# Score and mask products of causal attention as four 32-column matmuls, 128-column ones in the last six sixteenths of a batch, and an earlier shift transfer in step 1

## The chip, the core and the metric

The kernel runs on one core of one Trainium2 chip. The metric is the device time of one execution in microseconds (us). Three runs of the kernel before gave a median of 1259.95 us (1257.97 to 1264.47).

## What is computed

One gated cross-attention block and one mixture-of-experts block, with 8 batches, 512 rows, 256 channels, 16 heads of width 16, and 512 context keys ahead of the 512 own keys. The heart of it is

```python
q = x @ Wq                                   # x is layer-normalised
k, v = split(concat(mem, x) @ Wkv)           # 512 + 512 keys
dots = einsum('bhid,bhjd->bhij', q, k) * scale
mask = j_idx > i_idx + mem_len               # causal within the own keys
attn = softmax(where(mask, -inf, dots))
out = einsum('bhij,bhjd->bhid', attn, v) @ Wout + bout
x = x + tanh(g_xattn) * out
# then: layer norm, a gate that picks one of 8 experts by argmax, gelu(x w1 + b1) w2 + b2
x = x + tanh(g_ffn) * expert(x) * score
```

## The kernel before

The program has three parts. `project` computes queries, keys and values (queries and keys as bf16 parts, six of which are stacked so that one product over 96 rows has the precision wanted). `attend` is the attention with the router of the experts behind it, one batch after the other. `experts` runs the experts over sorted rows.

The change lies in `attend`. The first batch and the last stand in the program in full; the six between them are one loop body (`iterate`). A batch has four steps (q = 0 to 3), one for each four heads, and a step has 16 sixteenths (u = 0 to 15), four groups g of four heads h. In a sixteenth TensorE does:

- key scores (`key_scores`, L1087): keys on the PSUM partitions, queries along the columns, for one head and the key blocks of the group. Groups 0 and 1 have two products of 512 columns, group 2 has 512 and 384, group 3 has 256 and 128 in one bank. ScalarE takes the exponential of each bank (L1032). A ring of three banks `psS` lies between them.
- row scores (`row_products`, L115 to L117) of a later step, queries on the partitions: 512 columns, then 128 to 512, then the mask, which is a product of the identity with a 128-column mask added in PSUM. VectorE takes the maximum of the row (L122), which is needed as the softmax's shift. A ring of two `psA` pairs lies between them.
- values (`values`, L1099): an fp32 product with 32 output columns for each of the four heads of a step. The four heads' results lie at PSUM partitions 0, 32, 64 and 96 of `psO`. These products stand behind sixteenths 1, 5, 7, 9, 11, 13 and 15 of each step, and they use the exponentials of the group before.
- behind sixteenth 11 the maxima of the next step are transposed (`shift_rows`, L1077, 8 output columns). ScalarE copies them (L1043), and SyncE sends them into the stacked queries (`send_shift`, L637). The next step's first key score waits for that transfer.
- in some sixteenths a piece of the router of the batch before (`TAIL_ROW`, `TAIL_COL`): the output projection (L1109, in steps 1 and 2), transposes (L1117), the reduced rows (L1125, 16 output columns), logits (L1133) and ranks (L1146).

Every engine works through its instructions in the written order, and they meet at semaphores. SyncE issues nearly all transfers of `attend`: in each step the next stack of queries and keys (`load_stack`, 12 transfers, L151), the values (L157), `repack` of the step before (8 transfers, L644 and L645), in steps 0 and 1 one of w2 (L689), and the shift. The transfers of step 0 also hold the sums' way to DRAM and back (`collect`, `spread`, L650 to L659).

The scores have 128 output columns and the values, transposed maxima and reduced rows have 32, 8 and 16.

Of the kernel before, what the change touches and what calls it, by code (L numbers as in the profile page):

```python
# [13 lines left out]
P = 128  # L14
B, T, D = 8, 512, 256
TM = 512
KEYS = TM + T
HEADS, DH = 16, 16
QUADS = 4
HQ = HEADS // QUADS  # L20
# [13 lines left out]
SROWS = TERMS * DH  # L34
MROWS = 2 * HQ
# [72 lines left out]
    return w // 16, w // NB % HQ, w % NB  # L108


def row_products(pe, c, ar, ps, q, h, i):

    nk = TM + (i + 1) * P
    mine = ar.qs[q][0:SROWS, h, i * P:(i + 1) * P]
    pe.matmul(ps[:, 0:TM], mine, ar.ks[q][0:SROWS, h, 0:TM], start=True, stop=True)  # L115
    pe.matmul(ps[:, TM:nk], mine, ar.ks[q][0:SROWS, h, TM:nk], start=True, stop=False)  # L116
    return pe.matmul(ps[:, nk - P:nk], c["identb"][:], c["mask_q"][:], start=False, stop=True)  # L117


def row_maximum(dve, c, ps, q, h, i):  # L120
# [359 lines left out]
def attend(nc, c, ar, x, w1, b1, w2, parts_d, v_d, sums_d, inv_d, rows_d):  # L480
# [7 lines left out]
    with ExitStack() as s:  # L488
# [6 lines left out]
        qs, ks, vq, stk_in, v_in = ar.qs, ar.ks, ar.vq, ar.stk_in, ar.v_in  # L495
# [48 lines left out]
        psA = [s.enter_context(nc.psum_tensor(f"psA{p}", [P, KEYS], F32)) for p in range(2)]  # L544
        psS = [s.enter_context(nc.psum_tensor(f"psS{p}", [P, 512], F32)) for p in range(3)]
# [7 lines left out]
        row_done, row_read = sem("row_done"), sem("row_read")  # L553
# [63 lines left out]
        rows_r = Ring(2, PRO, row_names)  # L617
        cols_r = Ring(3, 2, col_names)
# [9 lines left out]
        with nc.Block() as block:  # L628
            @block.sync
            def _(sp):  # L630
# [36 lines left out]
                def body(b, first, last):  # L667
                    kind = (first, last)
                    for q in range(QUADS):
                        n = b * QUADS + q  # L670
                        bn, qn = (b, q + 3) if q == 0 else (b + 1, q - 1)
                        if q == 0 or not last:
                            wait(sp, col_done, cols_r.start(b, first) if q == 0 else cols_r.count(b, kind, "exp", q - 1, 15, 0))
                            load_stack(sp, ar, parts_d, bn, qn)
                            wait(sp, pv_done, 4 * n)
                            load_v(sp, ar, v_d, bn, qn)
                        if q == 1 and not first:
                            sp.wait_ge(ot_done, KC * b)
                        if not (first and q == 0):
                            repack(n - 1, (q - 1) % QUADS)  # L680
                        if q == 0 and not first:
                            collect(b - 1)
                        if q == 3:
                            if not first:
                                sp.wait_ge(col_done, cols_r.count(b, kind, "tail", 5))
                            load_x(b)
                        if q < 2:
                            wait(sp, w2_lo, 2 * b + q - 1)
                            sp.dma_start(stage[q][:].rearrange("p (k n) -> p k n", n=D),  # L689
                                         w2[bass.ds(b, 1), q * FF // 2:(q + 1) * FF // 2, :]  # L690
                                         .rearrange("a (k p) n -> p (a k) n", p=P)).then_inc(w2_in[q], 16)
                        if not (last and q == QUADS - 1):
                            send_shift((q + 1) % QUADS, cols_r.count(b, kind, "shift", q))
                        if q == 0 and not first:
                            spread(b - 1)
# [369 lines left out]

            @block.tensor
            def _(pe):
                def row_scores(ps, reused, q, h, i):

                    wait(pe, row_read, reused)  # L1070
                    row_products(pe, c, ar, ps, q, h, i).then_inc(row_done, 1)

                def shift_rows(n, ps, reused):
                    pe.wait_ge(shift_made, N_M * (n + 1))
# [6 lines left out]
                def key_scores(b, kind, q, u, k):  # L1081

                    wait(pe, col_read, cols_r.reused(b, kind, "exp", q, u, k))
                    ps, h = psS[cols_r.bank(kind, "exp", q, u, k)], u % HQ
                    for kb, q0, at in banks(u // 4)[k]:
                        nq = T - q0
                        ins = pe.matmul(ps[:, at:at + nq], ks[q][0:SROWS + MROWS, h, kb * P:(kb + 1) * P],  # L1087
                                        qs[q][0:SROWS + MROWS, h, q0:T], start=True, stop=True)
                    ins.then_inc(col_done, 1)

                def values(n, exped, q, g, parts=(0, 1)):
# [70 lines left out]
                for w in range(PRO):  # L1162
                    q, h, i = place(EARLY + w)
# [9 lines left out]
                def body(b, first, last):  # L1173
                    kind = (first, last)
                    for q in range(QUADS):
                        n = b * QUADS + q
                        pe.wait_ge(shift_in, 16 * (n + 1))
                        for g in range(4):
                            for h in range(HQ):
                                u = 4 * g + h  # L1180
# [3 lines left out]
                                if a:  # L1184
                                    d, ah, i = a
                                    aq = (q + d) % QUADS
                                    if u == 8:
                                        pe.wait_ge(stk_in[aq], 16 * 2 * TERMS * (b + 1 + (q + d) // QUADS))
                                    row_scores(psA[rows_r.bank(kind, "max", q, u)], rows_r.reused(b, kind, "max", q, u), aq, ah, i)
                                if not first and (q, u) in TAIL_ROW:  # L1190
                                    tail(b - 1, b, kind, "tail", TAIL_ROW[q, u])
                                if h == 1:
# [408 lines left out]
```

## Time and profile before

| | us |
|---|---|
| runs, median of 3 | 1259.95 (1257.97 to 1264.47) |
| profiled execution, its own time | 1264.11 |
| its span, first to last instruction | 1262.4 |
| first batch of `attend`, about 151.0 to 295.4 (with the end of `project` at its head) | 144.4 |
| loop over six batches, about 295.4 to 844.3 | 548.9 |
| last batch, to about 930 | 85.7 |
| experts, from about 960 | 302 |

The profiled execution is the one that the rows of this document come from. An instruction that lies in the engine's pipeline counts as busy, so that TensorE's busy share alone doesn't say how near it is to its limit: the distance from the start of one matmul to the start of the next does. In a timeline row several like instructions are merged, with their count behind the x. L1133 and the like are lines of the kernel above. PEld is the loading of the stationary operand.

### The profile page before, as it was taken

The page shows a single profiled execution, that of the slowest core. Times are in us where ns is not written, and L with a number is a line of the kernel's source. Part 1 is how long each engine was busy: PE and PEld are TensorE (multiplying, and loading weights), DVE is VectorE, ACT ScalarE, POOL GpSimd, SP SyncE. Part 2 cuts the span into 40 slices and gives each one's busy share as a digit, 9 for nine tenths or more (in the row PEclk, how much of TensorE's full clock was granted, in tenths as well). Part 3 has the DMA queues.
Part 4 walks back from the last instruction along what each step waited for, and adds up shares of the span by engine and source line. Part 5 has one row for each costly group of instructions (what it writes and reads, how often), then busy time and mean ns, then how long its engine had stood idle before and what let it go on. Part 6 is the DMA issues. An engine that isn't in the chain of part 4 may idle for free. (4 is left out here: it accounts for less than half of the span.)

```text
span 1262.4 us, 28537 instructions
## 1 busy us (share of the span) xinstructions
PE 1125.2 (89%) x8626; PEld 622.9 (49%) x8627; DVE 831.9 (66%) x1405; ACT 711.6 (56%) x1585; POOL 345.4 (27%) x361
## 2 busy tenths in 40 slices
PE   4998999999999999999999999999961349999997
PEld 2655554333443444444443443433311149999996
DVE  5743348777778778878778777778501626676665
ACT  2554453676676676676667667666742324444443
POOL 5643240221322323223223223133231402111111
PEclk9998997999999999999999999999975569999999
DMA  4599955665664754845745756663014456666662
GB/s 138 217 311 273 344 212 145 114 97 118 122 110 99 130 95 104 143 76 113 135 77 125 121 91 123 110 107 86 25 41 161 161 199 223 235 231 224 238 236 99
DMA packets 96228, 189.67 MB, mean 150 GB/s; under 512 B 18029, under 2 KB 58799, under 8 KB 89904
## 3 DMA queue, kind: packets, MB, share of 16 engines
q1 hardware_dynamic: 92720, 180.56, 56.0%
q0 software_dynamic: 3456, 8.46, 2.4%
q8 instruction: 27, 0.44, 0.2%
q14 instruction: 25, 0.20, 0.1%
HBM read 95.95 MB, written 46.88 MB: 113 GB/s over the span
## 5 line engine op out<-in xcount | busy, mean ns | idle before, releaser
L122 DVE TENSOR_REDUCE nm<-psA 128x1 f32<-128x640 f32 x500 | 502.8, 1021 | 147.5 <-PE psA L117 140.5
L1032 ACT ACTIVATE wide<-psS 128x512 f32<-128x512 f32 (+1 forms) x896 | 445.7, 575 | 190.1 <-PE psS L1087 188.1
L1087 PE MATMUL psS<-W 104*128 104x512 bf16 (+3 forms) x1024 | 288.8, 346 | 15.5 <-ACT wide L1032 14.0
L1099 PE MATMUL psO<-wide,W 128*32 128x512 f32 (+3 forms) x2048 | 226.8, 526 | 1.7 <-POOL wide L746 1.6
L115 PE MATMUL psA<-W 96*128 96x512 bf16 x500 | 193.6, 387 | 7.1 <-ACT wide L1032 3.3
L746 POOL TENSOR_SCALAR_AFFINE_SELECT wide<-wide 128x512 f32<-128x512 f32 x128 | 78.3, 635 | 438.8 <-ACT wide L1032 438.8
L1087 PEld LDWEIGHTS psS<-W 104*128 104x128 bf16 x1024 | 79.6, 97 | 229.4 <-ACT wide L1032 188.1
L1422 ACT ACTIVATE g<-fH,b1T 128x128 f32<-128x128 f32 x320 | 91.4, 368 | 118.8 <-PE fH L1511 115.8
L116 PE MATMUL psA<-W 96*128 96x128 bf16 x500 | 150.9, 302 | 0.0
L1511 PE MATMUL fH<-hh,wide 128*128 128x128 bf16 x1920 | 121.8, 221 | 5.6 <-DVE hh L1448 5.6
L1511 PEld LDWEIGHTS fH<-hh,wide 128*128 128x128 bf16 x1920 | 115.1, 99 | 7.8 <-issue 6.1
L1522 PE MATMUL fY<-W,gh 128*128 x640 | 111.4, 273 | 1.2 <-issue 0.6
L117 PE MATMUL psA<-mask_q,identb 128*128 128x128 bf16 x500 | 111.0, 222 | 0.0
L1402 POOL DMA_INDIRECT out_dram<-res,ids x40 | 40.8, 1020 | 204.6 <-DVE res L1472 202.9
L281 POOL TENSOR_TENSOR part<-rest,part 128x512 bf16<-128x512 f32 x48 | 63.9, 1336 | 99.4 <-ACT part L367 99.0
L1522 PE MATMUL fY<-W,gl 128*128 x320 | 87.2, 273 | 0.0
L117 PEld LDWEIGHTS psA<-mask_q,identb 128*128 128x128 bf16 x500 | 48.6, 97 | 62.4 <-issue 3.6
L317 DVE SCALAR_TENSOR_TENSOR rest<-pairQ,part 128x512 f32<-128x512 f32 x32 | 21.8, 682 | 79.1 <-ACT part L360 79.1
L1099 PEld LDWEIGHTS psO<-wide,W 128*32 128x32 f32 x2048 | 43.8, 108 | 54.0 <-issue 44.9
L1109 PE MATMUL psA<-wout,ot 128*128 128x256 f32 x128 | 37.8, 425 | 34.8 <-POOL ot L731 25.9
L1522 PEld LDWEIGHTS fY<-W,gh 128*128 128x128 bf16 x640 | 62.4, 97 | 11.4 <-issue 3.3
L115 PEld LDWEIGHTS psA<-W 96*128 96x128 bf16 x500 | 48.7, 97 | 38.6 <-DVE nm L122 13.3
(176 smaller groups left out, 1222.0 us busy)
## 6 DMA issues: line engine op xcount, KB each, us to landing
wide<-W SPq DMA_DIRECT2D x40, 1024.0 KB
W<-qk_parts SPq DMA_DIRECT2D x192, 128.0 KB, 5.1
qk_parts<-part SPq DMA_DIRECT2D x16, 1152.0 KB, 6.3
v_quads<-vs SPq DMA_DIRECT2D x8, 2048.0 KB, 9.6
W<-v_quads SPq DMA_DIRECT2D x32, 512.0 KB, 7.1
W<-qk_parts SPq DMA_DIRECT2D x192, 64.0 KB, 4.6
stage<-in_L_ffn_w_dram SPq DMA_DIRECT2D x16, 512.0 KB, 4.0
wide<-in_L_ffn_w_dram SPq DMA_DIRECT2D x4, 2048.0 KB, 7.9
```

Source lines behind the costliest of these rows:

```text
L115: pe.matmul(ps[:, 0:TM], mine, ar.ks[q][0:SROWS, h, 0:TM], start=True, stop=True)
L116: pe.matmul(ps[:, TM:nk], mine, ar.ks[q][0:SROWS, h, TM:nk], start=True, stop=False)
L117: return pe.matmul(ps[:, nk - P:nk], c["identb"][:], c["mask_q"][:], start=False, stop=True)
L122: return dve.tensor_reduce(c[f"nm{q % 2}"][:, i, h:h + 1], ps[:, 0:TM + (i + 1) * P], AX.X, ALU.max, negate=True)
L281: pool.tensor_tensor(part[p][hf][:, 2, k * 512:(k + 1) * 512], rest[u % 2][:], part[p][hf][:, 1, k * 512:(k + 1) * 512], ALU.subtract).the ...
L746: pool.affine_select(out=diagonal, in_=diagonal, compare_op=ALU.is_ge, fill=0.0, base=0, pattern=[[0, HQ], [1, P]], channel_multiplier=-1) ...
L1032: act.activation(pr[g % 2][:, h, 512 * k:512 * k + width(bank)], psS[cols_r.bank(kind, "exp", q, u, k)][:, 0:width(bank)], ACT.Exp).then_i ...
L1087: ins = pe.matmul(ps[:, at:at + nq], ks[q][0:SROWS + MROWS, h, kb * P:(kb + 1) * P], qs[q][0:SROWS + MROWS, h, q0:T], start=True, stop=True)
L1099: ins = pe.matmul(psO[32 * h:32 * h + 32, q0:T], vq[q][:, kb, h, :], pr[g % 2][:, h, at:at + T - q0], start=kb == 0, stop=kb == KB - 1)
L1422: ins = act.activation(g[r % 2][:, f, :], psH[2 * (r % 2) + j][:, k, :], ACT.Gelu, bias=b1T[:, bass.ds(e * FC + f, 1)])
L1511: ins = pe.matmul(psH[2 * p + j][:, k, :], own[p][:, kc, a, f * P:(f + 1) * P], hh[p][:, kc, b, :], start=n == 1, stop=n == 3 * KC)
L1522: ins = pe.matmul(psY[p][:, 0:D], (gl if b else gh)[p][:, f, :], W2[:, bass.ds(at + (f * 2 + a) * D, D)], start=f == 0 and m == 0, stop=f ...
```

## The change

`row_products` gets an argument `cols`. With 32 it computes the scores and the mask as four products of 32 output columns each, written side by side to partitions 0, 32, 64 and 96, with the same moving operand. `key_scores` does the same. `tile_columns` chooses 32, and 128 in step 3 from sixteenth 10 on. The row products ahead of the first batch (in `project` and at the head of `attend`) keep 128. In step 1 of every batch but the first SyncE sends the shift ahead of its wait for the products `ot` and of `repack`.

```diff
-def row_products(pe, c, ar, ps, q, h, i):
+def row_products(pe, c, ar, ps, q, h, i, cols=P):
 
     nk = TM + (i + 1) * P
-    mine = ar.qs[q][0:SROWS, h, i * P:(i + 1) * P]
-    pe.matmul(ps[:, 0:TM], mine, ar.ks[q][0:SROWS, h, 0:TM], start=True, stop=True)
-    pe.matmul(ps[:, TM:nk], mine, ar.ks[q][0:SROWS, h, TM:nk], start=True, stop=False)
-    return pe.matmul(ps[:, nk - P:nk], c["identb"][:], c["mask_q"][:], start=False, stop=True)
+    for lo, hi in ((0, TM), (TM, nk)):
+        for o in range(0, P, cols):
+            pe.matmul(ps[o:o + cols, lo:hi], ar.qs[q][0:SROWS, h, i * P + o:i * P + o + cols],
+                      ar.ks[q][0:SROWS, h, lo:hi], start=True, stop=lo == 0)
+    for o in range(0, P, cols):
+        ins = pe.matmul(ps[o:o + cols, nk - P:nk], c["identb"][:, o:o + cols], c["mask_q"][:], start=False, stop=True)
+    return ins
...
                         if q == 1 and not first:
+                            send_shift(2, cols_r.count(b, kind, "shift", 1))
                             sp.wait_ge(ot_done, KC * b)
                         if not (first and q == 0):
                             repack(n - 1, (q - 1) % QUADS)
...
-                        if not (last and q == QUADS - 1):
+                        if q in (0, 2) or q == 1 and first or q == QUADS - 1 and not last:
                             send_shift((q + 1) % QUADS, cols_r.count(b, kind, "shift", q))
...
+                def tile_columns(q, u):
+
+                    return P if q == QUADS - 1 and u >= 10 else 32
...
-                        ins = pe.matmul(ps[:, at:at + nq], ks[q][0:SROWS + MROWS, h, kb * P:(kb + 1) * P],
-                                        qs[q][0:SROWS + MROWS, h, q0:T], start=True, stop=True)
+                        for o in range(0, P, cols):
+                            ins = pe.matmul(ps[o:o + cols, at:at + nq], ks[q][0:SROWS + MROWS, h, kb * P + o:kb * P + o + cols],
+                                            qs[q][0:SROWS + MROWS, h, q0:T], start=True, stop=True)
```

How the order on the engines changes is seen at two places. On TensorE, in the loop body, step 0, sixteenth 11 and the values and transposed maxima behind it. Before (`psS<-W` are key scores, `psA<-W` row scores, `psO` values; the first number is the output columns):

```order
L1087 MATMUL psS<-W 128x512
L100 REGISTER_ALU
L1087 MATMUL psS<-W 128x384
L100 REGISTER_ALU
L115 MATMUL psA<-W 128x512
L116 MATMUL psA<-W 128x512
L117 MATMUL psA<-mask_q,identb 128x128
L1099 MATMUL psO<-wide,W 32x512 x4
L1074 ISA
L100 REGISTER_ALU
L1077 MATMUL psS<-identb,mp 8x128 x4
```

And now:

```order
L1096 MATMUL psS<-W 32x512 x4
L100 REGISTER_ALU
L1096 MATMUL psS<-W 32x384 x4
L100 REGISTER_ALU
L116 MATMUL psA<-W 32x512 x8
L119 MATMUL psA<-mask_q,identb 32x128 x4
L1108 MATMUL psO<-wide,W 32x512 x4
L1082 ISA
L100 REGISTER_ALU
L1085 MATMUL psS<-identb,mp 8x128 x4
```

The sequence is the same, each of the five products is four, and the output columns no longer change between 128 and 32. Counted over such lists, the places where one matmul has 128 output columns and its neighbour 32 or fewer fall from 55 to 9 in the first batch, from 56 to 20 in the loop body (six passes), and from 59 to 23 behind the loop. The loop body's matmul and load instructions rise from 1264 to 3004, an fp32 product of the values counted as the two of each that the trace shows.

The second place is the end of the loop body on TensorE, the last two sixteenths of step 3. These products have kept 128 output columns, and the rows now are those of before but for the line numbers. Behind the branch the body begins again, with a key score of step 0, sixteenth 0, which is now `32x512 x4`:

```order
L1096 MATMUL psS<-W 128x256
L1096 MATMUL psS<-W 128x128
L100 REGISTER_ALU
L116 MATMUL psA<-W 128x512 x2
L119 MATMUL psA<-mask_q,identb 128x128
L1104 REGISTER_ALU
L1108 MATMUL psO<-wide,W 32x384 x4
L627 REGISTER_ALU
L627 COMPARE_AND_BRANCH
```

What has moved is nothing here, but the branch's target lies 3219 instructions back (with 215 of registers and waits) where it lay 1479.

The third place is on SyncE, step 1 of the loop body. Before, the end of `repack` (`pk<-raw`, `sums<-raw`), the transfer of w2 and then the shift (`W<-mT`):

```order
L644 DMA pk<-raw 16x512
L645 DMA sums<-raw 1x512
L689 ISA
L689 DMA stage<-in_L_ffn_w_dram 128x4x256
L635 REGISTER_ALU
L637 DMA W<-mT 8x4x512
L100 REGISTER_ALU
L151 ISA
L151 DMA W<-qk_parts 16x4x512
```

And now, from the load of the values to the first of `repack`:

```order
L160 ISA
L160 DMA W<-v_quads 128x1024
L638 REGISTER_ALU
L640 DMA W<-mT 8x4x512
L647 DMA pk<-raw 16x512
L648 DMA sums<-raw 1x512
```

The shift has moved ahead of the eight transfers of `repack` and the one of w2.

## Rows read from the trace of the kernel before

**Rows 1.** Windows: length, busy of PE, PEld, DVE, ACT, POOL; PEclk, DMA share, GB/s.

```profile
151.00:295.40 144.40, 138.80 (x782) 62.86 (x781) 99.60 (x123) 80.89 (x169) 29.94 (x32) 0.94 0.59 147
295.40:844.30 548.90, 535.46 (x3816) 230.01 (x3815) 426.58 (x638) 375.00 (x768) 152.78 (x170) 1.00 0.61 111
844.30:930.00 85.70, 81.11 (x535) 30.61 (x533) 50.16 (x79) 59.02 (x121) 24.87 (x27) 0.96 0.26 60
```

**Rows 2.** Timeline of PE: start, length, count; into the values and out.

```profile
601.87 0.22 PE L117 MATMUL psA<-mask_q,identb 128*128 128x128 bf16 x1
602.02 1.06 PE L1099 MATMUL psO<-wide,W 128*32 128x512 f32 x8
603.02 0.55 PE L1087 MATMUL psS<-W 104*128 104x512 bf16 x2
603.41 0.38 PE L115 MATMUL psA<-W 96*128 96x512 bf16 x1
603.63 0.22 PE L116 MATMUL psA<-W 96*128 96x128 bf16 x1
603.68 0.22 PE L117 MATMUL psA<-mask_q,identb 128*128 128x128 bf16 x1
```

**Rows 3.** Timeline of PE: values, transposed maxima, key score.

```profile
425.44 1.07 PE L1099 MATMUL psO<-wide,W 128*32 128x512 f32 x8
426.32 0.39 PE L1077 MATMUL psS<-identb,mp 128*8 128x128 bf16 x4
426.64 0.34 PE L1087 MATMUL psS<-W 104*128 104x256 bf16 x2
```

**Rows 4.** Timeline of PE: the values of two blocks.

```profile
390.26 0.86 PE L1099 MATMUL psO<-wide,W 128*32 128x256 f32 x16
391.05 0.60 PE L1087 MATMUL psS<-W 104*128 104x512 bf16 x2
```

**Rows 5.** Line L1099 between 602.0 and 602.1 us.

```profile
L1099 PEld LDWEIGHTS psO<-wide,W x8: 106/108/109, 602.0 to 602.1; 128*32 128x32 f32 x8
L1099 PE MATMUL psO<-wide,W x4: 617/617/617, 602.0 to 602.0; 128*32 128x512 f32 x4
```

**Rows 6.** Windows: groups 0, 1, 3 of step 0, group 1 of step 3.

```profile
389.20:394.10 4.90, 4.54 (x39) 2.20 (x38) 4.06 (x5) 4.39 (x10) 3.72 (x4) 1.00 1.03 174
394.10:399.80 5.70, 5.66 (x38) 1.98 (x37) 4.33 (x6) 4.16 (x9) 0.40 (x1) 1.00 1.05 236
405.40:410.00 4.60, 4.60 (x39) 1.89 (x38) 4.19 (x5) 2.36 (x6) 1.27 (x3) 1.00 0.16 25
463.00:469.70 6.70, 6.65 (x47) 2.93 (x45) 4.99 (x12) 4.34 (x10) 0.00 (x0) 1.00 0.87 202
```

**Rows 7.** DMA queues: the loop's first pass, then its second.

```profile
q8 instruction: 6, 0.10, 0.6%
...
q1 hardware_dynamic: 7504, 9.67, 57.7%
```

**Rows 8.** DMA queue q8 over the whole span, and L650 to landing.

```profile
q8 instruction: 27, 0.44, 0.2%
...
DMA to landing us min/median/max: 1.6/1.7/3.4
```

**Rows 9.** Timeline around the branch back, 478 to 480.3 us.

```profile
478.48 0.33 PE L1087 MATMUL psS<-W 104*128 104x256 bf16 x2
480.01 0.60 PE L1087 MATMUL psS<-W 104*128 104x512 bf16 x2
```

**Rows 10.** Timeline of ACT, SyncE and PE: the shifts of steps 0 and 1.

```profile
405.74 0.82 SPq L637 DMA_DIRECT2D W<-mT  x1
409.24 0.60 PE L1087 MATMUL psS<-W 104*128 104x512 bf16 x2
426.82 0.59 ACT L1043 ACTIVATE mT<-psS 8x512 bf16<-8x512 f32 x1 [1.01 <-PE psS L1077]
427.44 0.81 SPq L637 DMA_DIRECT2D W<-mT  x1
```

More of the change, by code:

```diff
@@ L1067, in _, with row_scores @@
             def _(pe):
-                def row_scores(ps, reused, q, h, i):
+                def tile_columns(q, u):
+                    return P if q == QUADS - 1 and u >= 10 else 32
+                def row_scores(ps, reused, q, h, i, cols=P):
                     wait(pe, row_read, reused)
-                    row_products(pe, c, ar, ps, q, h, i).then_inc(row_done, 1)
+                    row_products(pe, c, ar, ps, q, h, i, cols).then_inc(row_done, 1)
                 def shift_rows(n, ps, reused):
@@ L1083, in key_scores @@
                     wait(pe, col_read, cols_r.reused(b, kind, "exp", q, u, k))
-                    ps, h = psS[cols_r.bank(kind, "exp", q, u, k)], u % HQ
+                    ps, h, cols = psS[cols_r.bank(kind, "exp", q, u, k)], u % HQ, tile_columns(q, u)
                     for kb, q0, at in banks(u // 4)[k]:
                         nq = T - q0
-                        ins = pe.matmul(ps[:, at:at + nq], ks[q][0:SROWS + MROWS, h, kb * P:(kb + 1) * P],
-                                        qs[q][0:SROWS + MROWS, h, q0:T], start=True, stop=True)
+                        for o in range(0, P, cols):
+                            ins = pe.matmul(ps[o:o + cols, at:at + nq], ks[q][0:SROWS + MROWS, h, kb * P + o:kb * P + o + cols],
+                                            qs[q][0:SROWS + MROWS, h, q0:T], start=True, stop=True)
                     ins.then_inc(col_done, 1)
@@ L1188, in body @@
                                         pe.wait_ge(stk_in[aq], 16 * 2 * TERMS * (b + 1 + (q + d) // QUADS))
-                                    row_scores(psA[rows_r.bank(kind, "max", q, u)], rows_r.reused(b, kind, "max", q, u), aq, ah, i)
+                                    row_scores(psA[rows_r.bank(kind, "max", q, u)], rows_r.reused(b, kind, "max", q, u), aq, ah, i, tile_columns(q, u))
                                 if not first and (q, u) in TAIL_ROW:
```

## The prediction, made before the changed kernel was run

> **What bounds the kernel now.** I read the windows by stage first, then the timeline of TensorE in one pass of the loop, then the windows of single groups of four sixteenths, and last the DMA queues. The attention takes 779 of 1262 us, and TensorE is busy for 535 of the loop's 549 us at the full clock of 2.4 GHz (PEclk 1.00), against 427 for VectorE and 375 for ScalarE [rows 1]. That busy share alone says little. The reader should look at the distances between starts. In one mode TensorE is at its pace: 0.05 us for a product of 128 columns, from 603.63 to 603.68 [rows 2]. But from the mask product at 601.87 to the first value product at 602.02 there are 0.15 us, 0.10 more than the 0.05. From that to the next key score there are 1.00 us [rows 2], where the transposed maxima, which have 8 output columns, come 0.88 us after the start of values of the same size [rows 3]: 0.12 less. And from the fourth and last of the transposed maxima, some 0.17 us behind the first at 426.32, to the key score at 426.64 there are again 0.15 instead of 0.05. So each passage from 128 output columns to 32 or fewer costs about 0.10 us and each passage back 0.10 to 0.12, whatever the engines around do. The first matmul behind a passage is longer as well: the two key scores of 512 and 384 columns take 0.39 us to the next start [rows 2], where 896 columns at 2.4 GHz are 0.37. I take 0.23 us for a pair of passages (0.10 + 0.12 + 0.01).
>
> TensorE doesn't bound every group. In group 0 of step 0 it is busy for 4.54 of 4.90 us and ScalarE for 4.39; in groups 1 and 3 of that step TensorE is busy for all but 0.04 us [rows 6]. Group 1 of step 3, which holds the router's logits, lasts 6.7 us where the same group of step 0 lasts 5.7; VectorE has 12 operations there where it has 6. I count the savings of that chain's groups as lost.
>
> **The change part by part.** *Passages removed.* The counts of the order are 55 to 9 in the first batch, 56 to 20 in each of six passes, 59 to 23 behind the loop: 46 + 216 + 36 = 298 single passages, or 149 pairs. At 0.23 us that is 34 us if all of it counts. By place: the first batch has no router, so all of its 23 pairs count. In a pass, of 18 pairs 3 lie in groups 0 and 1 of step 3, in the router's chain, which I take off: 15. In the last batch, where row scores end with the middle of step 2, PE and ScalarE (81 and 59 us busy of 86 [rows 1]) wait for each other in turn behind that; I count 10 of 18. The sum is 23 + 90 + 10 = 123 pairs, 28 us.
>
> *One matmul becomes four.* The trace has no bf16 product in four column tiles. The nearest rows are the values: four fp32 products with their loads side by side. Of L1099, all 8 loads and the first 4 products start within one tenth of a microsecond [rows 5], and the pair of passes over 512 columns takes 0.88 us in all [rows 3], which is little more than twice 1024 column times (0.85). So four tiles stream at once, at the cost of one. An fp32 column takes two column times, so bf16 has twice the instructions for the same time, and the tightest place is a product of 128 columns, mask and short blocks: four loads and four products in the 0.05 us of [rows 2]. From rows 5, 12 instructions start in at most 0.08 us (602.02 to 602.10), below 7 ns for one, and 8 of them take at most 0.056: just enough. The other question is the seam: whether the first tile of a group can start when its own predecessor ends, or waits for the last tile, about 0.02 us behind it. The value products of two blocks have three seams: from 390.26 to 391.05 is 0.79 [rows 4]; streaming is 2 x (512 + 256) column times, 0.64; with the passage back of 0.12 there are 0.03 left for three seams, so at most 0.01 each. I take 0. The bounds are 0 and, if each of the 2266 groups of four (1740, 290 and 236 in loop, first and last batch; a sixth of the instructions added) pays 0.02, plus 45 us. Smaller loads can't gain below what a stream takes, so below nothing I put nothing.
>
> *Loads of the stationary operand.* They lie beside the running stream, and a load of 32 fp32 columns takes 106 to 109 ns beside one of four [rows 5]. They stay hidden as long as the next group's can be pulled ahead; the price if not is in the seam's bound above.
>
> *The longer program.* In the first pass of the loop the queue q8 fetches 6 blocks of instructions, 0.10 MB, some 16 KB each; in the second pass there is none [rows 7]. So the loop's code of now 1479 instructions for TensorE stays on the chip and the branch back is free. The changed body has 3219, or 2.2 times as many, and would take 13 blocks. If they don't fit, each pass fetches 13 blocks, which by itself is hidden: a block of 256 instructions lasts 91/13 = 7 us (a pass lasts 548.9/6 = 91.5 us [rows 1]), and one block's transfer takes 0.002 x 16 x 1262 / 27 = 1.5 us [rows 8]. What isn't hidden is the branch back, since its target has to be fetched on demand. Its bounds are 0 (the code still fits, or the fetch is ahead) and a short transfer's 1.7 us from issue to landing (L650) plus 1.5 us for the block, 3.2 us [rows 8]. Work that is queued ahead of the branch covers a part. The sixteenth and the values in front of the new pass last from 478.48 to 480.01 [rows 9], 1.5 us, and they keep their 128 columns in the change. So I take 1.5 us (3.2 less 1.5, rounded down) for each of the six branches: 9 us. The Trainium skill speaks against the change here (Runtime: NRT & Kernel Launch, Instruction fetch mechanics): TensorE's instruction memory holds 2048 instructions, and a taken branch to code outside it waits for a DMA fetch. By that rule 1479 fit, which agrees with the absence of q8 in the second pass, and 3219 don't. And on the passages (TensorEngine Tiling (Array Packing), Key Properties): a change of tiling mode drains the engine, which is what the 0.15 and 1.00 us of rows 2 show.
>
> *The shift in step 1.* SyncE now waits in step 1 for the shift ahead of the 8 transfers of `repack` and w2. In the trace ScalarE's copy for step 1 ends at 426.82 + 0.59 = 427.41 and the transfer starts at 427.44 [rows 10], so nothing is gained there today. With 11 pairs removed ahead of it in a pass (7 in step 0 and 4 in step 1), the copy comes up to 2.5 us sooner, and by the old order SyncE would be late by about that. The step's shift needs no more than about 2.5 us from 427.44 to its landing, and TensorE needs it at 433, so even that lateness cost little. I take 0. What is pushed back is `repack` and w2, 9 issues of 0.4 to 0.5 us, and behind them the next loads of the stack, by at most 2 us; these are needed only in step 3. In step 0 the margin is narrower: the transfer starts at 405.74, its 0.82 us of issue and 1.7 of flight (L650's, as the nearest) end at 408.3, and TensorE uses it at 409.24 [rows 10]. Two pairs and a passage fall away between them, 0.6 us. Some 0.3 us of margin stay, so 0; a lateness of 0.2 in seven batches would be 1.4 us.
>
> *Sum.* Minus 28, plus 9, is minus 19 us: the span goes from 1262.4 to 1243, and the profiled execution's own time from 1264.1 to 1245. That execution was 4.2 us above the median of the runs, so the median goes from 1260 to about **1241 us**.
>
> **The rivals.** (A) The branch costs nothing, since the fetch of the body's head is done by the time. For it: the loop's blocks came one at a time in the first pass without a longer pass, 6 in 91 us [rows 7]. Against it: a branch taken to code that has gone isn't in this trace. The time is 1260 - 28 = 1232. (B) The branch costs more than its cover, the full 3.2 us and more, as SyncE's and the others' waits don't overlap with it: 6 x 3.2 = 19, so 1260 - 9 = 1251. (C) Slower: four tiles in bf16 don't join at the seams or can't be issued in 7 ns for each instruction. One mechanism, the seam in each group of four, most of all at the products of 128 columns, at 0.02 us for each: + 45 - 28 + 9 = +26, and with some of it hidden in the groups in which ScalarE bounds, 1275 to 1286. It decides from 0.009 us on (19/2266). Rows 4 speak against it. (D) TensorE gets faster but ScalarE and VectorE, at 4.39 of 4.90 us in group 0 and 4.19 of 4.60 in group 3 [rows 6], take its place in half of the groups, while the branch costs 9 us: 14 - 9 = 5 us, so 1255. The passages would be gone from the timeline and the waits for ACT and DVE longer.
>
> **How the numbers follow.** I give my forecast 0.48, A 0.18, B 0.12, C 0.13 and D 0.09. The forecast's own range is 1233 to 1249. A's lower end is all of 149 pairs with a free branch, 1260 - 34 = 1226; the range goes from 1226 to 1263, which leaves out most of C. What a measurement can tell from no change is 0.5%, 6.3 us, so below 1253.7 is faster and above 1266.3 slower. Forecast and A are faster for all but 0.02, two thirds of B are: 0.74 with a bit of D. C is slower: 0.13. The rest, a third of B and most of D, is 0.13.
>
> **What would show it.** Right: value products start 0.05 us behind a mask product of 128 columns, and the transposed maxima are no longer the only ones that follow the values in 0.88 us; the loop's pass takes 91.5 - 15 x 0.23 + 1.5 = 89.6 us; q8 fetches 13 blocks in every pass, and TensorE has a gap of 1 to 2 us once a pass, between the last values and the first key score. The first batch, which has no branch, is 5 us shorter. Wrong: starts of a group's first tile more than 0.06 us apart at 128 columns or 0.22 at 512 (C), or no gap at the branch (A), or a pass of over 91 us with long waits for ScalarE (D). If the first batch doesn't get shorter, the price of the passages is wrong.

## The result: 1.0% slower, and where the time went

The changed kernel takes 1273.37 us (median of 4 runs, 1271.79 to 1275.91), the kernel before 1260.49 in the runs beside it. The ratio is 1.010 with a 95% interval of 1.007 to 1.013. I had predicted 1241 us, with 1226 to 1263 as the range. The profiled execution of the changed kernel has a span of 1270.0 us against 1262.4.

To compare the three stages of `attend` I cut them at instructions: the first key score of the first batch, of the loop and of the last batch, and the last value product. (The cuts of [rows 1] are rounder: the loop's first key score starts at 296.94 us, not at 295.4.) First batch, loop and last batch, of the kernel before and then of the changed one (columns: length, busy of PE, PEld, DVE, ACT and POOL, PEclk, DMA share, GB/s):

```profile
211.63:296.94 85.31, 83.91 (x578) 32.19 (x577) 65.17 (x73) 58.78 (x120) 15.25 (x19) 0.97 0.64 106
296.94:846.16 549.22, 535.78 (x3820) 230.16 (x3817) 426.57 (x643) 375.17 (x768) 152.83 (x171) 1.00 0.61 111
846.16:936.87 90.71, 83.91 (x564) 31.33 (x561) 49.80 (x82) 61.63 (x127) 26.80 (x31) 0.96 0.24 57
...
209.60:289.52 79.92, 78.53 (x1447) 40.10 (x1450) 64.52 (x73) 58.67 (x120) 15.16 (x19) 0.97 0.69 114
289.52:860.93 571.41, 528.73 (x9041) 262.54 (x9036) 433.22 (x642) 375.06 (x768) 152.97 (x171) 0.97 0.59 109
860.93:946.17 85.24, 77.19 (x1272) 34.86 (x1265) 49.92 (x84) 61.74 (x127) 26.94 (x31) 1.00 0.27 62
```

The first batch is 5.4 us shorter, at the same granted clock of 0.97. The last batch is 5.5 us shorter, but its granted clock was 0.96 before and is 1.00 now, so that some 3 of the 5.5 us are the clock's. The loop is 22.2 us longer, and TensorE is busy in it for 7 us less and was granted 0.97 of its clock, where it had 1.00. So the change works where the code runs straight on, and loses in the loop. Another 2.0 us ahead of the first batch (211.63 to 209.60) and 1.7 behind the last lie in code that the change doesn't touch.

**The passages are gone.** The timeline of TensorE in the changed kernel, beside [rows 2, 3] (start, length, count behind the x):

```profile
399.08 0.62 PE L1096 MATMUL psS<-W 104*32 104x512 bf16 x8
399.52 0.61 PE L116 MATMUL psA<-W 96*32 96x512 bf16 x8
399.96 0.23 PE L119 MATMUL psA<-mask_q,identb 128*32 128x128 bf16 x4
400.02 1.03 PE L1108 MATMUL psO<-wide,W 128*32 128x512 f32 x8
...
639.76 1.03 PE L1108 MATMUL psO<-wide,W 128*32 128x512 f32 x8
640.62 0.34 PE L1096 MATMUL psS<-W 104*32 104x256 bf16 x8
```

From the mask to the values there is 0.06 us instead of 0.15, from the values to the next key score 0.86 instead of 1.00. Eight products of 32 x 512, two groups of four, take 0.44 us (399.08 to 399.52), where 1024 columns at 2.4 GHz are 0.427. The four masks of 128 columns take 0.06 us. So four tiles run at the cost of one, with no seam that can be seen.

**The stop behind each branch.** The timeline of TensorE in the changed kernel around the first taken branch of the loop, beside [rows 9]; the bracket is idle time of the engine and what ended it:

```profile
377.87 0.85 PE L1108 MATMUL psO<-wide,W 128*32 128x384 f32 x8
381.03 0.62 PE L1096 MATMUL psS<-W 104*32 104x512 bf16 x8 [2.30 <-issue]
381.74 0.23 PE L119 MATMUL psA<-mask_q,identb 128*32 128x128 bf16 x3
384.82 0.29 PE L119 MATMUL psA<-mask_q,identb 128*32 128x128 bf16 x1 [2.85 <-issue]
```

There are two stops, not one. The first is the forecast one. The loop's branch on TensorE's sequencer (nanoseconds, least, median and most; the least is the last one, which isn't taken) lasts 3.4 to 3.9 us where it is taken:

```profile
L627 PEldq COMPARE_BRANCH  x6: 83/3659/3852, 376.8 to 859.2; - x6
```

From its start at 376.8 to the first key score at 381.03 there are 4.2 us. Work that was queued ahead covers 1.9 of them, and TensorE idles for 2.30.

The second stop comes 42 instructions later and parts four like products of one mask, three before it and one behind it. No data can be missing between them, so it is the code that is missing: there one block of instructions ends and the next isn't there. The queue of instructions agrees. It has no packet from 379.5 to 381.4 us and this one from 381.4 to 383.5, so the next block is sent for only when the head's block is running:

```profile
q8 instruction: 1, 0.02, 5.1%
```

The waits of TensorE over the whole loop, worst first (total, how often, longest), say the same:

```profile
PE psA L119 <- issue: 13.4, 5, 2.9
PE psS L1096 <- issue: 10.6, 5, 2.3
PE psS L1096 <- ACT wide L1036: 7.3, 21, 0.4
```

Five and five: six passes have five taken branches. Together they are 24.0 us, 4.8 us a branch. The granted clock shows the rest (windows of the changed kernel, columns as above):

```profile
381.00:382.00 1.00, 0.94 (x19) 0.54 (x19) 0.00 (x0) 0.52 (x2) 0.80 (x1) 1.00 0.97 199
382.40:384.40 2.00, 0.00 (x0) 0.00 (x0) 0.00 (x0) 0.16 (x1) 1.63 (x2) 0.50 0.93 190
384.80:389.20 4.40, 4.38 (x53) 2.22 (x57) 1.78 (x2) 1.81 (x4) 0.00 (x0) 0.51 0.83 172
...
391.80:396.00 4.20, 4.20 (x80) 1.89 (x80) 3.43 (x4) 3.26 (x7) 0.00 (x0) 1.00 0.14 31
```

The clock falls to its lower level, 1.2 GHz, behind the first stop and while the second is going on; TensorE then works at that level for some 4 us and at 2.4 GHz again after that. In the 4.38 us that it is busy there it loses 0.49 x 4.38 = 2.1 us of full-speed work. Behind the other four second stops it was granted 0.54, 0.60, 0.56 and 0.52 for 3.7, 3.7, 5.9 and 4.3 us, which costs 1.7, 1.5, 2.6 and 2.0 us. So the five branches cost 24.0 us of stops and 9.9 of clock, 34 us together, or 6.8 for one.

**The fetches.** The instruction queue over the whole span, beside [rows 8], and in one later pass, 390 to 486 us, where [rows 7] show none before:

```profile
q8 instruction: 121, 1.98, 0.8%
...
q8 instruction: 15, 0.25, 1.3%
```

In a pass, 15 blocks are fetched: the 13 or 14 in which the body of 3219 instructions lies, and, as I read it, what is fetched beyond its end.

### The profile page after: what moved, and what is told of

It reads as the page before. It is cut to its first block and busy times, and to the rows that moved or that the text cites. A ratio compares the mean times of both kernels' runs of the same rounds, so it can differ in the third digit from the quotient of the medians.

```text
span 1270.0 us, 42133 instructions
## 1 busy us (share of the span) xinstructions
PE 1102.1 (87%) x15424; PEld 663.7 (52%) x15425; DVE 836.8 (66%) x1405; ACT 711.7 (56%) x1585; POOL 344.6 (27%) x361
## 5 line engine op out<-in xcount | busy, mean ns | idle before, releaser
L1096 PE MATMUL psS<-W 104*32 104x512 bf16 (+3 forms) x3808 | 311.7, 354 | 27.1 <-ACT wide L1036 13.4
L116 PE MATMUL psA<-W 96*32 96x512 bf16 (+4 forms) x3676 | 279.8, 345 | 11.2 <-DVE nm L125 5.3
L1108 PE MATMUL psO<-wide,W 128*32 128x512 f32 (+3 forms) x2048 | 224.2, 522 | 1.8 <-POOL wide L750 1.8
L1096 PEld LDWEIGHTS psS<-W 104*32 104x32 bf16 x3808 | 107.1, 97 | 208.0 <-ACT wide L1036 140.9
L116 PEld LDWEIGHTS psA<-W 96*32 96x32 bf16 (+1 forms) x3676 | 105.8, 98 | 69.3 <-DVE nm L125 17.7
L119 PE MATMUL psA<-mask_q,identb 128*32 128x128 bf16 (+1 forms) x1838 | 125.1, 223 | 13.4 <-issue 13.4
L119 PEld LDWEIGHTS psA<-mask_q,identb 128*32 128x32 bf16 (+1 forms) x1838 | 58.2, 96 | 69.6 <-issue 20.0
L284 POOL TENSOR_TENSOR part<-rest,part 128x512 bf16<-128x512 f32 x48 | 63.9, 1335 | 97.6 <-ACT part L370 97.1
L1108 PEld LDWEIGHTS psO<-wide,W 128*32 128x32 f32 x2048 | 50.0, 112 | 24.7 <-issue 9.7
L438 PE MATMUL psV<-wkv_s,xcT 128*128 128x256 f32 x256 | 57.3, 380 | 0.0
```

What stands on the lines that cost most here:

```text
L116: pe.matmul(ps[o:o + cols, lo:hi], ar.qs[q][0:SROWS, h, i * P + o:i * P + o + cols], ar.ks[q][0:SROWS, h, lo:hi], start=True, stop=lo == 0)
L119: ins = pe.matmul(ps[o:o + cols, nk - P:nk], c["identb"][:, o:o + cols], c["mask_q"][:], start=False, stop=True)
L284: pool.tensor_tensor(part[p][hf][:, 2, k * 512:(k + 1) * 512], rest[u % 2][:], part[p][hf][:, 1, k * 512:(k + 1) * 512], ALU.subtract).the ...
L438: ins = pe.matmul(psV[t % 2][:, n, :], xcT[p][:, kc, (2 * t + n) * P:(2 * t + n + 1) * P], wkv_s[:, kc, D:2 * D], start=kc == 0, stop=kc = ...
L1096: ins = pe.matmul(ps[o:o + cols, at:at + nq], ks[q][0:SROWS + MROWS, h, kb * P + o:kb * P + o + cols], qs[q][0:SROWS + MROWS, h, q0:T], st ...
L1108: ins = pe.matmul(psO[32 * h:32 * h + 32, q0:T], vq[q][:, kb, h, :], pr[g % 2][:, h, at:at + T - q0], start=kb == 0, stop=kb == KB - 1)
```

## Experiments

### TensorE's loop written out

Two kernels, the changed one and the one before, each with the same edit, so that neither has a branch on TensorE:

```diff
-                iterate(pe, body)
+                body(0, True, False)
+                for b in range(1, B - 1):
+                    body(b, False, False)
+                body(B - 1, False, True)
```

The changed kernel so:

> TensorE's program has the six middle batches written out, so no branch back; the other engines keep their loop; all else as in the changed kernel. Theory 1, the branch: each of the five taken branches costs the changed kernel about 8.2 us (a pass behind one takes 96.4 us, the pass entered without one 88.1), so 5 x 8.2 = 41 us go: 1273 - 41 = 1232 us, all passes at 88.1, q8 fetching all the way without a gap. Theory 2, the tiled products are themselves slower in the later passes (seams, issue, contention with the fetches of instructions): at least 1262 us, since the fetches stay as frequent.

Measured: 1241.83 us (1241.14 to 1242.79), ratio 0.985 (0.982 to 0.989), 31.5 us less than the changed kernel. That is theory 1, but not its price of 8.2 us for a branch: 1232 is missed by 10. Its instruction queue over the whole span moves nearly as many blocks as with the loop's branches (121), and yet both stops are gone:

```profile
q8 instruction: 105, 1.72, 0.7%
```

Fetching in sequence is hidden; the branch isn't. Counted from one first key score to the next, the passes take 89.0 to 90.8 us, where the looped kernel's between two branches take 96.0 to 97.6. The whole loop takes 537.5 us against 571.4: 33.9 us less, as much as the stops and the clock had cost.

The kernel before, written out:

> The kernel before with the same six batches written out on TensorE. Theory 1: its branch was free (0.2 us), so 1260 us within 3; a pass stays at 91.5 us, a little less if the computation of wait values on TensorE's sequencer had cost anything. Theory 2 (a straight program is faster by itself, for reasons apart from the branch's target): 1250 us or less, and the gain of e1 would be partly this.

Measured: 1261.38 us, ratio 1.001 (0.999 to 1.003), with passes of 91.6 us against 91.5 (but for one of 93.2). So its branch was free, and the fair worth of the 32-column tiles and the shift together is 1261.4 - 1241.8 = 20 us.

### The kernel before with two batches in one pass

```diff
-                iterate(pe, body)
+                body(0, True, False)
+                with pe.Fori(0, (B - 2) // 2) as i:
+                    body(2 * i + 1, False, False)
+                    body(2 * i + 2, False, False)
+                body(B - 1, False, True)
```

> The kernel before, TensorE's loop as three passes of two batches each, so that the body has some 2960 instructions where it had 1479; all products with 128 columns. Theory 1 (size of the body alone decides): two taken branches, each 3.5 to 8.2 us, so 1267 to 1277 us, q8 fetching in every pass and a gap at each branch. Theory 2 (the many small instructions are needed for the stall): 1260 us, no gap.

Measured: 1266.32 us, ratio 1.004 (1.003 to 1.006). The products are those of before, only the body is twice as long, and there are two taken branches instead of five. TensorE's waits for issue in the passes concerned, the timeline behind the first of the branches and the window behind it are

```profile
PE psS L1087 <- issue: 4.4, 2, 2.5
...
480.68 0.60 PE L1087 MATMUL psS<-W 104*128 104x512 bf16 x2 [1.86 <-issue]
...
480.60:486.00 5.40, 5.32 (x33) 2.47 (x34) 1.93 (x3) 2.98 (x6) 3.03 (x4) 0.68 0.98 205
```

The two batches behind a branch are 3.4 and 4.0 us longer than the others, and the median is just below theory 1's range. So the length of the body alone brings the first stop; narrow tiles aren't needed for it. The second stop is absent here; where this body's head lies in its block wasn't counted. The clock fell behind both stops, of 1.86 and 2.51 us, to 0.68 and 0.67 over the next 5 us: one stop is enough for that.

### The changed kernel with the loop's head moved

If the second stop is the end of a block, it must go when the head of the loop stands at the beginning of one. Here the first batch gives up 210 instructions:

```diff
-                    return P if q == QUADS - 1 and u >= 10 else 32
+                    return P if q == QUADS - 1 and u >= (3 if first else 10) else 32
```

> The changed kernel with 128-column products also in step 3, sixteenths 3 to 9, of the first batch, which is not in the loop: 210 instructions fewer ahead of the loop, so that the loop's head lies 210 instructions earlier. In the changed kernel 42 instructions run behind the branch before a second gap of 2.85 us; if that gap is the end of a 16 KB block of 256 instructions, the head now lies near a block's start and 252 run before the next block is wanted. Theory 1: the second gap goes in all five passes, and with it some of the time at half clock: 14 to 25 us less, plus 0.7 us for three pairs of passages in the first batch, 1249 to 1260 us. Theory 2 (the second gap is a wait of TensorE for something else, such as a bank or a transfer): it stays where it is, 1274 us.

Measured: 1264.51 us, ratio 1.003 (1.002 to 1.005), 9 us less than the changed kernel although nothing in the loop was edited and the first batch has more passages. Theory 1 had said 14 us at the least. TensorE's waits in the loop and the windows behind the first and the second taken branch:

```profile
PE psS L1096 <- issue: 11.6, 5, 2.5
...
PE psO L1108 <- issue: 3.2, 4, 1.0
...
384.10:392.00 7.90, 7.82 (x140) 4.17 (x144) 4.51 (x5) 5.86 (x12) 2.98 (x4) 0.78 1.04 199
...
478.00:486.00 8.00, 6.79 (x144) 3.71 (x148) 5.27 (x6) 6.45 (x13) 3.11 (x4) 1.00 1.02 205
```

The second stop, 13.4 us in five, is gone: behind the first branch TensorE is busy for 7.82 of 7.90 us. So it was a matter of where the head lies in its block. Two things make the gain smaller than forecast. The clock still falls, to 0.76 to 0.79 over 7 to 8 us behind four of the five branches, and stays at 1.00 behind the second, after a stop of 2.51 us; that is a loss of 6.6 us where it was 9.9. And there are four other stops, 3.2 us together. They part value products some 62 us behind a head (446.32 behind 384.15), and nothing here shows what makes them.

### How long a body may be

Four kernels have 32 columns only in part of the loop's body; the rest of the body has 128. In the first two the head stands where it does in the changed kernel, about 214 instructions into a block of 256 (the 42 behind it in the order are the rest); in the last two the first batch is shortened as above, and it stands at about 4.

```diff
                 def tile_columns(q, u, kind):

+                    if kind == (False, False):
+                        return 32 if q == 0 else P
                     return P if q == QUADS - 1 and u >= 10 else 32
```

> The changed kernel with 32-column products in the six looped batches only in step 0; first and last batch as changed. The loop's body has 1958 instructions for TensorE (1478 before, 3218 in the changed kernel) and 42 passages (56, 20). Theory 1 (the code memory holds 2048 instructions): nothing is fetched from the second pass on, the branch takes 0.2 us, a pass 91.5 - 7 x 0.2 = 90.1 us, and with 5 us from the first and 3 from the last batch the time is 1244 us, within 4. Theory 2 (any growth of the body brings the fetch back, or blocks count by where they lie): gaps at the branch as in the changed kernel, 1270 us or more.

Measured: 1282.30 us, ratio 1.017 (1.014 to 1.021): theory 2.

The second has `q == 0 or q == 1 and u < 8` there:

> As the run with step 0, and also sixteenths 0 to 7 of step 1 in 32 columns: 2198 instructions in the body, 150 above 2048, 36 passages. Theory 1: the whole body is fetched again in every pass, with both gaps behind each of the five branches, as the head still lies where it did in its block: 5 x 8 us, less what the three pairs give: 1244 + 40 - 3 = 1281 us, within 8. Theory 2 (cost grows with the number of fetched blocks above the memory's size, one here): 1245 to 1255 us.

Measured: 1283.28 us, ratio 1.018 (1.016 to 1.021), with passes of 97.6 to 98.3 us and both stops: theory 1's time. Its limit of 2048 instructions had already fallen with the run before.

The third is the first with the head moved:

> The kernel with step 0 of the loop in 32 columns (1958 instructions of TensorE in the body, which had to be fetched again in each pass), with 210 instructions fewer in the first batch, so that the body's head moves from about 214 instructions into its block of 256 to about 4 and the body lies in 8 blocks instead of 9. Theory P (what counts is in how many blocks the body lies, and 8 fit): no packet of instructions behind the loop's first pass, branches of 0.2 us, passes of 89 to 91 us, 1243 to 1252 us. Theory Q (8 are too many as well, since one block is kept for what is fetched ahead): fetches in each pass, a branch of 3.4 to 4.1 us, but no second gap, passes of 93 to 95 us, 1262 to 1272. Theory R (the position doesn't matter): 1280 to 1285, as its twin.

Measured: 1263.41 us, ratio 1.001 (0.999 to 1.003): theory Q. The fourth has `q == 0 and u < 8`, 1718 instructions:

> As the run before it, with only the first half of step 0 in 32 columns: 1718 instructions in the body, 7 blocks. Theories P and Q: it stays on the chip, no packets behind the first pass, branches of 0.2 us; the passages saved in the body are few, so passes of 90.5 to 91.5 us and 1250 to 1258 us. Theory R' (the limit is below 1718): a branch of 3.4 us or more in each pass and 1265 to 1275.

Measured: 1248.12 us, ratio 0.990 (0.987 to 0.994), 2 us below the expected range: P or Q, and with the third, Q. The instruction queue in one later pass of the first (393 to 489 us) and of the third (390 to 485), each with its waits of TensorE for issue in the loop, is, first the one with the head at 214,

```profile
q8 instruction: 9, 0.15, 0.7%
...
PE psA L119 <- issue: 14.1, 5, 3.4
PE psS L1098 <- issue: 9.8, 5, 2.2
```

and for the one with the head at 4, where the queue's row is the same,

```profile
PE psS L1098 <- issue: 10.3, 5, 2.4
```

The fourth has no packet of this queue in its later passes, branches of 0.21 us and passes of 90.87 us (but for the first, 91.3, and one of 92.5). Its body has 6 single passages fewer than the kernel before, 3 pairs, and its passes are 91.53 - 90.87 = 0.66 us shorter, 0.22 for a pair.

| body | instructions | head at | blocks | fetched in each pass | pass, us |
|---|---|---|---|---|---|
| before | 1479 | – | 6 or 7 | none | 91.5 |
| fourth | 1718 | 4 | 7 | none | 90.9 |
| third | 1958 | 4 | 8 | yes | 92 to 95 |
| first | 1958 | 214 | 9 | yes | 97 to 99 |
| second | 2198 | 214 | 10 | yes | 98 |

What follows: the limit lies between 7 and 8 blocks of 256 instructions that the body touches, or between 1718 and 1958 instructions. No run has the same number of instructions in 7 blocks and in 8, so which of the two counts isn't shown. A limit of 2048 instructions is excluded. The third's 8 blocks and one beyond its end make its 9 fetches, which fits a memory of 8 blocks of which one goes to the block fetched ahead; for the first, 9 and one beyond would be 10, and the window shows 9, so this last reading is likely and not proved. The first two show besides that half a remedy is worse than the whole change: they pay each branch in full, and save fewer passages.

### The shift in step 1

I had put this move at 0. The changed kernel with SyncE's order of before:

```diff
-                            send_shift(2, cols_r.count(b, kind, "shift", 1))
                             sp.wait_ge(ot_done, KC * b)
...
-                        if q in (0, 2) or q == 1 and first or q == QUADS - 1 and not last:
+                        if not (last and q == QUADS - 1):
```

> The changed kernel with SyncE's order of before: the shift of step 1 behind repack and w2. Theory 1 (my term of 0): the transfer leaves up to 2.5 us later than it could and still lands ahead of step 2: 1273 us within 3. Theory 2 (it is late): step 2 begins 1 to 2 us later in seven batches, 1280 to 1287 us.

Measured: 1299.05 us, ratio 1.030 (1.027 to 1.034): 26 us more than the changed kernel, where theory 2 had 7 to 14. That could have been a child of the stops, so the two other corners were run. The kernel before with the move alone:

> Kernel before with SyncE's new order in step 1 alone. Theory: with 128-column products and free branches the copy of the shift ends as the transfer is reached (427.41 and 427.44 in the trace), so the order gains nothing: 1258 to 1263 us, ratio 0.998 to 1.002. Rival: the head of step 2 is late in the kernel before as well and the move is a gain of its own, by over 0.5 us in each of seven batches: 1254 to 1257. Rival on the other side: w2 and repack, pushed back by the wait, make the router's chain or the next loads late: 1263 to 1268.

Measured: 1260.14 us, ratio 0.999 (0.997 to 1.001). There the move is worth nothing. And the changed kernel without branches, with the old order:

> The changed kernel with TensorE's loop written out (no branch: 1241.8 us), with SyncE's order of before in step 1. Theory S (the move is worth what the earlier copy makes it worth, without regard to branches): TensorE waits 2 to 3 us for the shift at the head of step 2 in each batch, 1250 to 1270 us. Theory B (the shift is late only where the branches and the fetches of instructions made SyncE late): the move is worth nothing here, 1240 to 1244 us.

Measured: 1262.45 us (1252.22 to 1269.70), ratio 1.000 (0.997 to 1.003), against 1241.83: 21 us. Theory B falls, and S holds. The rows are of its slowest execution, 1269.70 us. Its waits of TensorE in the loop are led by the shift (20.0 us in seven waits, up to 5.7), and the timeline of one pass tells why. ScalarE's copy, then SyncE's row (in order of time for SyncE):

```profile
PE psS L1095 <- DMA W<-mT: 20.0, 7, 5.7
...
710.30 0.59 ACT L1046 ACTIVATE mT<-psS 8x512 bf16<-8x512 f32 x1 [0.81 <-PE psS L1095]
...
693.18 8.49 SPq L662 DMA_DIRECT2D hT<-inv_sums  x16
701.95 6.76 SPq L154 DMA_DIRECT2D W<-qk_parts  x12
...
713.77 1.27 SPq L692 DMA_DIRECT2D stage<-in_L_ffn_w_dram  x1
715.15 0.81 SPq L640 DMA_DIRECT2D W<-mT  x1
```

The copy ends at 710.89 and its transfer starts at 715.15, 4.3 us late, where before it started 0.03 us after the copy [rows 10]. SyncE has issued since 693 with no pause over 0.3 us. In the kernel written out, with the new order, the same wait is 3.0 us in the whole loop:

```profile
PE psS L1096 <- DMA W<-mT: 3.0, 4, 1.3
```

The rows suggest two reasons for the lateness, which no run separates: the copy comes sooner, and SyncE has become slower at the same work. The 16 transfers of `hT` take 7.27 us in the kernel before in each pass without a fetch of instructions, and longer where one falls into them (before: the sixth and the seventh pass over this line, and queue q8 in 866 to 876 us):

```profile
774.68 7.27 SPq L659 DMA_DIRECT2D hT<-inv_sums  x16
866.46 8.55 SPq L659 DMA_DIRECT2D hT<-inv_sums  x16
...
q8 instruction: 1, 0.02, 0.7%
```

The changed kernel in the loop, with queue q8 in 501 to 511 us:

```profile
501.22 9.86 SPq L662 DMA_DIRECT2D hT<-inv_sums  x16
...
q8 instruction: 2, 0.03, 1.5%
```

Over all eight batches of all fourteen kernels the 16 transfers take 7.3 to 7.4 us where no block is fetched meanwhile, 7.8 to 9.1 with one block and 7.5 to 9.9 with two. So a fetch makes SyncE slower, mostly by about 1 us for a block. That is a regularity of the traces, not an experiment on its own.

### 32 columns everywhere, without branches

With the loop written out, length costs nothing, and so neither do the 128-column products that had been left in step 3. This kernel is the first of the experiments with

```diff
-                    return P if q == QUADS - 1 and u >= 10 else 32
+                    return 32
```

> The changed kernel with TensorE's middle batches written out, and 32 columns also in the last six sixteenths of a batch. Three more pairs of passages fall in each of eight batches. If each is worth what the others are (0.2 us): 1242 - 5 = 1237 us. If the next batch's first key scores wait for the shift's transfer, as they come sooner and the transfer doesn't: 1242 us, with PE waiting for the transfer by 0.3 to 0.6 us at the head of each batch.

Measured: 1236.24 us (1233.87 to 1236.89), ratio 0.980 (0.977 to 0.982). It is the fastest of all, 24 us below the kernel before. Five of its six passes take 88.4 to 88.9 us.

## Why the prediction was wrong

**The longer program: the step that failed.** It said "1.5 us for each of the six branches: 9 us", with bounds of 0 and 3.2 for one. Measured are five branches at 6.8 us, 34 us, and with the loop written out the runs are 31.5 us shorter. Three things were missing. First, the on-demand fetch of the head was sized too small: 4.2 us from the branch to the first key score, against 3.2 as the upper bound. The cover was 1.9 us, more than the 1.5 that I took, and still 2.3 us were left. Second, I treated the fetch of the other 12 blocks as hidden, because a block lasts 7 us on average. The average doesn't hold for the block that is jumped into: the head stood 42 instructions before the end of its block, which TensorE runs through in under 1 us, while the next block takes 3 us more to come. The number of instructions between the loop's head and the next multiple of 256 was in the order of the program and could have been counted. Third, the idle stretches lowered the clock to 1.2 GHz for a time, 9.9 us of work in all. And six passes have five taken branches. Rival B, "3.2 us and more", had the direction and not the size; the range ended at 1263.

**The shift in step 1: also wrong.** "I take 0" holds for the kernel before (0.999) and not for the changed one, where the move is worth 26 us with branches and 21 without. My working had the facts: a start 0.03 us after the copy, a copy that comes up to 2.5 us sooner. It then used a need at 433 us that moves forward as well when TensorE gets faster, and it left no room for SyncE's issues getting slower. Since the change contains the move, this error did no harm to the sum; had the move been missing, the result would have been 1299.

**The passages: right in price.** The forecast for the first batch was 5.3 us (23 pairs) and 5.4 were measured, at the same granted clock. A pair is worth 0.22 in the fourth of the partial bodies and 0.23 in the first batch. With the branches taken away, the whole is 20 us against the forecast 28: the passes are 1.95 us shorter (91.54 to 89.59 on average), not 3.45, so 9 of the loop's 20.7 us don't come. TensorE's waits grow by about as much. In the loop of the kernel before, and in that of the changed kernel written out, the largest are:

```profile
PE psS L1087 <- ACT wide L1032: 8.5, 24, 0.4
PE psA L115 <- ACT wide L1032: 3.3, 6, 0.6
...
PE psS L1096 <- ACT wide L1036: 8.4, 24, 0.4
PE psA L116 <- DVE nm L125: 6.5, 10, 1.0
```

With the 3.0 us for the shift, 1.9 more for VectorE and 1.4 for GpSimd these are 21.2 us, where the kernel before has 11.8. The place is the stretch with the router's output projection. From the transposed maxima of step 0 to those of step 1 it takes 21.7 us before, in every pass, and 20.7 to 23.4 now, which on average is no gain, with SyncE's `hT` transfers late ahead of it.

The last batch gave 5.5 us where I had counted 2.3 for 10 of 18 pairs. Most of the difference is the clock, as the window of the last batch in the kernel before with the shift moved shows, which was granted 1.00 there:

```profile
844.40:932.54 88.14, 80.92 (x565) 30.95 (x562) 49.91 (x82) 61.64 (x127) 26.80 (x31) 1.00 0.25 58
```

Against the 85.24 us of the changed kernel, at the same clock, that is 2.9 us.

**Seams: rightly 0.** Rival C gave a time of 1275 to 1286, near the measured one, by a mechanism that the trace refutes: the groups run at 0.44 us for 1024 columns and four masks in 0.06. The first batch, with 290 of 2266 groups, would have shown it and got shorter instead. Rival D isn't what made the kernel slower, and the waits for ScalarE, 7.3 us in the loop and 8.5 before, don't grow. But those for VectorE do, and in part they are why only 20 of the 28 us came.

The sum, made anew from the measurement: the loop's passes by forecast -20.7 us, the branches +34, what the passes gain less +9; that is +22.3, and 22.2 were measured. First and last batch are -10.9, and -3.7 lie in code that is the same, which makes the 7.6 us between the two spans. The medians are 12.9 us apart, since the profiled execution of the kernel before was 4 us above its median and that of the changed one 1.6 below.

The Trainium skill (Runtime: NRT & Kernel Launch, Instruction fetch mechanics) says that a taken branch whose target isn't in the current window of two blocks of 256 instructions waits for a fetch of the target. These traces show such a wait at 3.3 to 4.1 us, but not for every such branch: the one back over the 1479 instructions of the kernel before, 6 or 7 blocks, took 0.21 us and fetched nothing. By the 2048 instructions that I took from there for TensorE's memory, the body of 1958 should have stayed as well, and it didn't. In both points the measurement decides. The same section also says that crossing a 16 KiB boundary is mostly hidden. In the loops written out it is; 42 instructions behind a branch it cost 2.85 us, and there too the measurement decides.

## What to carry to other kernels

Before making a loop body longer, count in how many blocks of 256 instructions it lies, from the head's own position, and how many instructions stand between the head and the end of its block: up to 7 blocks (1718 instructions) were free here; from 8 (1958) on a branch cost about 4 us (3.4 and 4.0 in the doubled body), or 6.8 with the head near a block's end. If the body can't be kept short enough, write the loop out on that engine alone, which here turned 1% slower into 1.5% faster, and 2% with the last wide products narrowed. And when one engine gets faster, look for the queue that works without a pause ahead of a transfer it needs: its slack in the old trace isn't the slack in the new one.

## What the hardware showed that I had not expected

- A body of 7 blocks of code stays on TensorE (no fetch, a branch of 0.21 us); one of 8 is fetched again in every pass.
- The next block is sent for only when the head's block is running: with 42 instructions to go the engine stood for 2.85 us, and with the head moved to its block's start there was no stop at that place.
- One idle stretch of 1.86 us was enough for the clock to fall to 1.2 GHz for part of the next microseconds; behind another, of 2.51 us, it stayed at 1.00.
- SyncE's 16 issues took 7.3 to 7.4 us with no block of instructions under way, 7.8 to 9.1 with one and 7.5 to 9.9 with two.
- Moving a loop's head by 210 instructions, with nothing changed in the loop, was worth 9 us of 1273.
